# Up-layer expert gathers of a mixture layer: the one-hot matrix held in the array, 512 table columns streamed, 32x32 blocks turned by the vector engine

## The chip, the cores and the metric

The kernel runs on one core of a Trainium2 chip. The time is the device time of one launch in microseconds (us), the median of several executions. The profile is one further execution, recorded by the hardware; "span" is the time from its first to its last instruction. Engines are PE (TensorE: MATMUL, and PEld, its weight loads), DVE (VectorE), ACT (ScalarE), POOL and SP. PE holds a stationary operand and streams a moving operand past it; results go to PSUM, which is emptied ("evacuated") by DVE or ACT.

## What is computed

Eight batches (B = 8) of 1024 tokens of 128 values go through a transformer block: layer norm, attention with two heads and RMS-normalized queries and keys, a residual, then a mixture layer, and a residual. The mixture layer takes groups of 8 tokens as one row of 32x32 values, so a batch has 128 rows. Cut to the part that the change touches:

```python
def kmoe(x_flat, W_router, A, B, scale, bias, d_in1, d_in2, d_out1, d_out2, top_k):
    logits = x_flat @ W_router.T
    vals, idx = jax.lax.top_k(logits, top_k)          # top_k = 2 of 64 experts
    probs = jax.nn.softmax(vals, axis=-1)
    xs = x_flat.reshape(-1, d_in1, d_in2)
    Ag = A[idx]                                        # up: 64x32 for each row and choice
    Bg = B[idx]
    Y = jnp.einsum('nkoi,nij,nkpj->nkop', Ag, xs, Bg)
    out = jnp.einsum('nkop,nk->nop', Y, probs).reshape(-1, d_out1 * d_out2)
    return out * scale + bias

h = kmoe(x_flat, W_up, A_up, B_up, scale_up, bias_up, 32, 32, 64, 64, 2)
h = jax.nn.gelu(h, approximate=False)
y = kmoe(h, W_down, A_down, B_down, scale_down, bias_down, 64, 64, 32, 32, 2)
```

## The kernel before

One program text orders all engines. `STEADY` is a list of steps for one turn; `scores.4/1` means step `scores`, part 4, of the batch one ahead. `PROGRAM` repeats the list over the turns, so that the attention of one batch lies among the mixture layer of the batch before it. Each engine's block walks through `PROGRAM` and issues, in that order, the instructions that belong to it; engines meet only at semaphores. An instruction that waits holds up everything behind it on its engine.

The steps that matter here, for one batch:
- `scores` (32 parts, L655): two matmuls of 512 columns into one of two PSUM banks; ACT takes the exponential of it (L348). `values` (32 parts, L666): 8 matmuls, recorded as 16, that accumulate the attention output; after every eighth part DVE divides (L548, L549: "heads").
- `qkv` (8 parts, L633): the projections; ACT copies them out, DVE sums squares (`ssq`, L521). `rms`: DVE normalizes and splits queries and keys in a run of 17 instructions (L525 to L540), with ACT copies between.
- `end.0`, `end.1`: statistics and scale factors (a chain of small DVE instructions, L448 to L451) of the last layer norm of the batch before.
- `logits`, `top2.0` (DVE finds the two experts and writes the one-hot matrix `oh`), `route.0` (PE turns it, L700; DVE and ACT write it out as `ohB` and `ohA`, 64 experts by 128 rows for each of the two choices, doubled to 128 partitions because a table is stored as a high and a low half), `prob.0`, `spread.0` (the softmax weights).
- `gather_b` and `gather_a` (8 parts each, L618): a part is 32 matmuls. The stationary operand is 32 table columns (one value of p, 32 values of j), the moving operand is the one-hot matrix of 32 rows for both choices, 64 columns. Four such matmuls, for the four groups of 32 rows, write to the four 32-partition quarters of a bank: partition j within the quarter, column (choice, row). They write every eighth column, so a bank holds 8 values of p. The copy out of PSUM (L275 on DVE, L318 on ACT, taking turns: the letters of `ONE_FILL`) writes runs of 8 values into `up_b` or `up_a`, which are indexed [j, row g, choice k, p].
- `stage1` (8 parts, L733; DVE multiplies by the probabilities, L577), `stage2` (4 parts, 128 records each, L745; DVE adds the bias with L582, which writes `tokT` at a step of 256 bytes), `gelu` (ACT), `hcopy`, and then the down layer: `dlogits`, `dgather_a`, `dgather_b` (L613), `dstage1`, `dstage2`.

All these steps but `scores` and `values` share a ring of four PSUM banks. `begin` makes PE wait, before it fills a bank, until the step that used the bank four fills earlier has been evacuated. `stage1.0` also waits for the last two parts of `gather_b`, `stage2.0` for the last two of `gather_a`.

## Time and profile before

| | us |
|---|---|
| median of 3 runs (949.15 to 951.48) | 951.45 |
| the profiled execution's own time | 950.01 |
| its span | 948.2 |

PE is busy 818.1 us of the span, DVE 690.8, ACT 556.4. Turns of the list follow each other from about 120 us to about 840 us; after that only the mixture layer of the last batch is left, with no attention beside it. A busy PE is an upper bound on its work, since matmuls overlap and each is shown with its latency; how much a step costs is read from the start of a step to the start of the next. The same holds for DVE: two instructions that need nothing from each other overlap a little, so the distance of their starts is less than the duration of one.

### The profile page before, as it was taken

The page shows a single profiled execution, that of the slowest core. Times are in us where ns is not written, and L with a number is a line of the kernel's source. Part 1 is how long each engine was busy: PE and PEld are TensorE (multiplying, and loading weights), DVE is VectorE, ACT ScalarE, POOL GpSimd, SP SyncE. Part 2 cuts the span into 40 slices and gives each one's busy share as a digit, 9 for nine tenths or more (in the row PEclk, how much of TensorE's full clock was granted, in tenths as well). Part 3 has the DMA queues.
Part 4 walks back from the last instruction along what each step waited for, and adds up shares of the span by engine and source line. Part 5 has one row for each costly group of instructions (what it writes and reads, how often), then busy time and mean ns, then how long its engine had stood idle before and what let it go on. Part 6 is the DMA issues. An engine that isn't in the chain of part 4 may idle for free.

```text
span 948.2 us, 53970 instructions
## 1 busy us (share of the span) xinstructions
PE 818.1 (86%) x25120; PEld 658.6 (69%) x25120; DVE 690.8 (73%) x1927; ACT 556.4 (59%) x1063; POOL 0.2 (0%) x4
## 2 busy tenths in 40 slices
PE   3569699989999899999999899989999899967681
PEld 2436377877779677877778677867878677857581
DVE  4999767697758977797859776896859645865653
ACT  4675766557674768468664668467664647424221
POOL 0000000000000000000000000000000000000000
PEclk9788799999999999999999999999999999968885
DMA  9400000000000000000000000000000000000000
GB/s 233 146 1 2 23 4 4 3 27 3 4 27 3 26 5 4 26 27 4 4 26 9 20 4 5 26 27 4 4 27 3 4 5 26 3 3 4 26 3 24
DMA packets 4752, 19.72 MB, mean 21 GB/s; under 512 B 944, under 2 KB 1456, under 8 KB 3888
## 3 DMA queue, kind: packets, MB, share of 16 engines
q1 hardware_dynamic: 4528, 16.27, 5.5%
q8 instruction: 197, 3.23, 1.4%
q14 instruction: 27, 0.22, 0.1%
HBM read 12.08 MB, written 4.19 MB: 17 GB/s over the span
## 4 chain that ended last, share of the span: by engine, by line
PE 77%; DVE 12%; issue 7%; ACT 3%; DMA 0%; ACTq 0%; DVEq 0%
PE bank L666 13%; PE bank L655 12%; PE ring L745 7%; PE ring L733 6%; PE ring L613 6%; PE ring L769 6%; PE ring L618 6%; PE ring L785 5%; PE ring L757 4%; PE ring L633 4%; PE ring L644 2%; PE ring L679 2%; PE ring L694 1%; DVE bn L440 1%; PE ring L628 1%
## 5 line engine op out<-in xcount | busy, mean ns | idle before, releaser
L348 ACT ACTIVATE pT<-bank,shift 128x512 f32<-128x512 f32 x256 | 189.0, 777 | 125.1 <-PE bank L655 124.5
L666 PEld LDWEIGHTS bank<-vv,pT 128*64 128x64 f32 x4096 | 130.5, 139 | 33.1 <-issue 27.5
L666 PE MATMUL bank<-vv,pT 128*64 128x65 f32 x4096 | 143.9, 225 | 7.0 <-issue 6.2
L655 PE MATMUL bank<-qT,kT 128*128 128x512 f16 x256 | 100.5, 393 | 15.1 <-ACT pT L348 8.0
L655 PE MATMUL bank<-qT_swapped,kT 128*128 128x512 f16 x256 | 99.4, 388 | 2.3 <-issue 2.3
L582 DVE TENSOR_TENSOR tokT<-ring,bup 128x512 f32<-128x512 f32 x64 | 61.8, 1041 | 47.8 <-PE ring L745 47.7
L745 PE MATMUL ring<-tok,ga 32*64 32x64 f32 x4096 | 71.8, 219 | 11.7 <-issue 11.5
L745 PEld LDWEIGHTS ring<-tok,ga 32*64 32x64 f32 x4096 | 65.3, 133 | 23.8 <-issue 21.4
L318 ACT ACTIVATE ga<-ring 128x512 f32<-128x512 f32 x64 | 38.1, 603 | 72.6 <-PE ring L613 61.5
L785 PE MATMUL ring<-ga,tok 64*32 64x32 f32 x4096 | 49.9, 202 | 26.7 <-issue 23.1
L785 PEld LDWEIGHTS ring<-ga,tok 64*32 64x32 f32 x4096 | 43.8, 114 | 39.7 <-issue 37.2
L733 PE MATMUL ring<-gb,xq 32*32 32x128 f32 x2048 | 62.3, 273 | 2.0 <-issue 2.0
L769 PE MATMUL ring<-gb,tok 64*64 64x64 f32 x2048 | 63.4, 219 | 0.2 <-issue 0.2
L769 PEld LDWEIGHTS ring<-gb,tok 64*64 64x64 f32 x2048 | 61.1, 135 | 2.3 <-issue 1.1
L733 PEld LDWEIGHTS ring<-gb,xq 32*32 32x32 f32 x2048 | 57.1, 129 | 7.2 <-issue 5.9
L655 PEld LDWEIGHTS bank<-qT,kT 128*128 128x128 f16 x256 | 24.8, 97 | 47.0 <-ACT pT L348 20.0
L388 ACT ACTIVATE tokT<-tokT 128x512 f32<-128x512 f32 x64 | 37.3, 624 | 26.1 <-DVE tokT L582 25.9
L577 DVE TENSOR_TENSOR tok<-ring,pb_up 128x512 f32<-128x512 f32 x64 | 43.4, 689 | 11.0 <-PE ring L733 10.4
L318 ACT ACTIVATE gb<-ring 128x512 f32<-128x512 f32 x64 | 38.1, 611 | 22.0 <-PE ring L613 16.5
L633 PE MATMUL ring<-wqkv,xnT 128*128 128x384 f32 x128 | 50.7, 516 | 0.0
L521 DVE TENSOR_REDUCE ssq<-split 128x4 f32<-128x256 f32 x64 | 26.2, 418 | 27.9 <-ACT split L330 27.5
L757 PE MATMUL ring<-wdn,tokT 64*64 64x64 f32 x2048 | 38.3, 229 | 7.6 <-issue 4.9
(134 smaller groups left out, 1430.4 us busy)
## 6 DMA issues: line engine op xcount, KB each, us to landing
xin<-in_x SPq DMA_DIRECT2D x8, 512.0 KB, 3.2
out<-ydn SPq DMA_DIRECT2D x8, 512.0 KB, 3.0
wdn<-in_w_down SPq DMA_DIRECT2D x1, 2048.0 KB, 22.1
gb<-in_a_up SPq DMA_DIRECT2D x2, 512.0 KB, 8.7
gb<-in_b_up SPq DMA_DIRECT2D x2, 512.0 KB, 12.0
ga<-in_a_down SPq DMA_DIRECT2D x2, 512.0 KB, 14.8
ga<-in_b_down SPq DMA_DIRECT2D x2, 512.0 KB, 17.8
bdn<-in_bias_down SPq DMA_DIRECT2D x1, 512.0 KB, 22.5
```

The source lines that it names most:

```text
L318: return A.activation(dst, src, ACT.Copy)
L348: A.activation(pT[:, i % RING, :], banks[i % 2][:, :], ACT.Exp, bias=shift[:, 0:1], scale=shift[:, 1:2]).then_inc(S["probs_ready"], 1)
L582: V.tensor_tensor(hid_block(f).rearrange("q p g -> q g p"), filled(step, b, f).rearrange("q (g p) -> q g p", g=8), bup[:, :].unsqueeze(1). ...
L613: last = M(bank[G * h:G * h + G, e:BANK:4], table[:, (4 * i + e) * F1:(4 * i + e + 1) * F1], hot[:, :, G * h:G * h + G], start=True, stop= ...
L633: M(begin(step, b, i)[:, 0:3 * C], xnT[:, i * P:(i + 1) * P], wqkv[:, :], start=True, stop=True).then_inc(S["ring_filled"], 1)
L655: last = M(banks[kt % 2][:, :], kT[:, h, kt * P:(kt + 1) * P], queries[:, h, qh * BANK:(qh + 1) * BANK], start=(part == 0), stop=(part == 1))
L666: last = M(banks[2 + u % 2][G * j:G * j + G, VW * q:VW * q + VW], pT[:, i % RING, P * q + G * j:P * q + G * j + G], vv[b % 2][:, kt, h, :] ...
L733: last = M(bank[Q * c:Q * c + Q, P * r:P * r + P], xq[Q * c:Q * c + Q, :, 4 * i + r], up_b[Q * c:Q * c + Q, 4 * i + r, :, :].rearrange("q ...
L745: last = M(pair[c % 2][G * (c // 2):G * (c // 2) + G, F1 * r:F1 * r + F1], up_a[Q * c:Q * c + Q, 8 * i + r, k, :], up_t[Q * c:Q * c + Q, 8 ...
L757: last = M(ring_bank(step, b, p % 2)[to:to + G, 0:E], tokT[G * h:G * h + G, p, :], wdn[G * h:G * h + G, p, :], start=(p < 2), stop=(p >= F ...
L769: last = M(bank[G * h:G * h + G, F1 * r:F1 * r + F1], hid[G * h:G * h + G, 8 * i + r, :], dn_a[G * h:G * h + G, 8 * i + r, :], start=True, ...
L785: last = M(bank[Q * q:Q * q + Q, t % 16 * D1:t % 16 * D1 + D1], hid[G * h:G * h + G, g, k * D1:(k + 1) * D1], dn_b[G * h:G * h + G, g, k * ...
```

## The change

A part of the up gathers becomes one matmul. The stationary operand is now the one-hot matrix of one choice (128 doubled experts by 128 rows), the moving operand is 512 table columns (16 values of p by 32 of j). The bank then holds rows on the partitions and (p, j) on the columns, so it has to be turned: DVE does it with one transpose of 32x32 blocks per part, straight from PSUM into `up_a` or `up_b`. Its output goes through p outermost and row g innermost, so each value lands 512 bytes from the one before. Part i now stands for choice i % 2 and 16 values of p. All 16 parts are evacuated by DVE, none by ACT. The list `STEADY` is written in another order, and the wait for the tables moves from `logits` to the gathers (first batch only).

```diff
-            "gather_b": "AD", "gather_a": "AD", "stage1": "DD", "dgather_a": "AD", "dgather_b": "AD", "dstage1": "DD"}
-BY_TURNS = {"gather_b", "gather_a", "dgather_a", "dgather_b"}
+            "gather_b": "DD", "gather_a": "DD", "stage1": "DD", "dgather_a": "AD", "dgather_b": "AD", "dstage1": "DD"}
+BY_TURNS = {"dgather_a", "dgather_b"}
...
-            else:
-                to = (up_a if stage == "gather_a" else up_b).rearrange("q g k p -> q k g p")[:, :, :, 8 * i:8 * i + 8]
-                last = copy(to, bank.rearrange("q (k g e) -> q k g e", k=2, e=8))
...
+                elif step in ("gather_b", "gather_a"):
+                    m, k = divmod(i, 2)
+                    to = (up_a if step == "gather_a" else up_b)[:, :, k, 16 * m:16 * m + 16].rearrange("q g p -> q p g")
+                    V.transpose(to, filled(step, b, i).rearrange("q (p j) -> q p j", j=D1)).then_inc(S["ring_by_D"], 1)
...
-                    for e in range(8):
-                        for c in range(4):
-                            last = M(bank[Q * c:Q * c + Q, e:BANK:8], table[:, (8 * i + e) * D1:(8 * i + e + 1) * D1],
-                                     hot[:, :, Q * c:Q * c + Q], start=True, stop=True)
+                    m, k = divmod(i, 2)
+                    last = M(bank, hot[:, k, :], table[:, BANK * m:BANK * m + BANK], start=True, stop=True)
...
-                        pe.wait_ge(s_tabs, 4)
...
+                        pe.wait_ge(s_tabs, 2)
...
+                        pe.wait_ge(s_tabs, 4)
```

Of the list, the stretch between `route.0` and `rms.0` before and now:

```diff
-values.6/1 top2.0 values.7/1 xnT.0/2 route.0 xnT.1/2 scores.9/1 qkv.0/2 scores.10/1 gather_b.0 gather_b.1 end.1/-1 gather_b.2
-gather_b.3 scores.11/1 qkv.1/2 scores.12/1 prob.0 gather_a.0 gather_a.1 gather_a.2 qkv.2/2 qkv.3/2 gather_b.4 gather_b.5
-gather_a.3 gather_a.4 qkv.4/2 scores.13/1 scores.14/1 gather_a.5 gather_a.6 gather_b.6 gather_b.7 spread.0 qkv.5/2 qkv.6/2
-qkv.7/2 gather_a.7 stage1.0 stage1.1 stage1.2 stage1.3 stage1.4 values.8/1 values.9/1 values.10/1 values.11/1 values.12/1
+scores.8/1 route.0 prob.0 xnT.0/2 end.2/-1 xnT.1/2 values.6/1 values.7/1 gather_b.0 scores.9/1 gather_b.1 gather_a.0 qkv.0/2
+qkv.1/2 scores.10/1 gather_b.2 values.8/1 gather_b.3 scores.11/1 gather_b.4 qkv.2/2 qkv.3/2 spread.0 scores.12/1 gather_b.5
+gather_b.6 qkv.4/2 gather_b.7 values.9/1 values.10/1 scores.13/1 gather_a.1 gather_a.2 qkv.5/2 stage1.0 stage1.1 stage1.2
+gather_a.3 gather_a.4 scores.14/1 values.11/1 gather_a.5 qkv.6/2 gather_a.6 qkv.7/2 gather_a.7 values.12/1 stage1.3 stage1.4
```

On PE, where the gathers of a middle batch begin; the names are the written and the read tiles (`ring` is the PSUM ring, `bank` the attention's banks). Before, from the turning of the one-hot matrix on:

```order
L700 MATMUL ring<-cst,oh 128x128 x2
L628 MATMUL ring<-cst,xn 128x128 x4
L655 MATMUL bank<-qT,kT 128x512
L655 MATMUL bank<-qT_swapped,kT 128x512
L633 MATMUL ring<-wqkv,xnT 128x384
L655 MATMUL bank<-qT,kT 128x512
L655 MATMUL bank<-qT_swapped,kT 128x512
L618 MATMUL ring<-ohB,tab 32x64 x128
L655 MATMUL bank<-qT,kT 128x512
L655 MATMUL bank<-qT_swapped,kT 128x512
L633 MATMUL ring<-wqkv,xnT 128x384
```

Four parts stood in a row there (128 matmuls). Now, from the same place on:

```order
L697 MATMUL ring<-cst,oh 128x128 x2
L626 MATMUL ring<-cst,xn 128x128 x8
L664 MATMUL bank<-vv,pT 64x65 x16
L617 MATMUL ring<-tab,ohB 128x512
L653 MATMUL bank<-qT,kT 128x512
L653 MATMUL bank<-qT_swapped,kT 128x512
L617 MATMUL ring<-tab,ohB 128x512
L617 MATMUL ring<-tab,ohA 128x512
L631 MATMUL ring<-wqkv,xnT 128x384 x2
L653 MATMUL bank<-qT,kT 128x512
L653 MATMUL bank<-qT_swapped,kT 128x512
L617 MATMUL ring<-tab,ohB 128x512
```

The parts stand singly, with scores, projections and attention values between them.

On DVE, the end of the same stretch before, from the second half of the gathers to the products of `stage1` (`ssq` are the sums of squares, `tok` takes the products):

```order
L275 COPY ga<-ring 128x2x32x8
L521 TENSOR_REDUCE ssq<-split 128x4 x2
L275 COPY gb<-ring 128x2x32x8
L275 COPY ga<-ring 128x2x32x8
L521 TENSOR_REDUCE ssq<-split 128x4
L275 COPY ga<-ring 128x2x32x8
L275 COPY gb<-ring 128x2x32x8
L572 COPY pb_up<-ring 128x64
L521 TENSOR_REDUCE ssq<-split 128x4 x3
L275 COPY ga<-ring 128x2x32x8
L577 TENSOR_TENSOR tok<-ring,pb_up 128x512 x5
```

DVE had every second part. Now, the whole run from the first transpose to the third product:

```order
L575 STREAM_TRANSPOSE gb<-ring 128x16x32 x2
L575 STREAM_TRANSPOSE ga<-ring 128x16x32
L517 TENSOR_REDUCE ssq<-split 128x4 x2
L575 STREAM_TRANSPOSE gb<-ring 128x16x32 x3
L517 TENSOR_REDUCE ssq<-split 128x4 x2
L568 COPY pb_up<-ring 128x64
L575 STREAM_TRANSPOSE gb<-ring 128x16x32 x2
L517 TENSOR_REDUCE ssq<-split 128x4
L575 STREAM_TRANSPOSE gb<-ring 128x16x32
L575 STREAM_TRANSPOSE ga<-ring 128x16x32 x2
L517 TENSOR_REDUCE ssq<-split 128x4
L577 TENSOR_TENSOR tok<-ring,pb_up 128x512 x3
```

It has all parts, and eleven of the sixteen stand ahead of the first product. Also on DVE, what follows the writing of the one-hot matrix before:

```order
L468 TENSOR_TENSOR oh<-cst,idx 128x256
L548 RECIPROCAL rden<-bank 128x4
L549 TENSOR_TENSOR y<-bank,rden 128x4x64
L567 TENSOR_SCALAR ohB<-ring,unscale 128x256
L517 TENSOR_SCALAR xnT<-ring,gam 128x512
L521 TENSOR_REDUCE ssq<-split 128x4
L275 COPY gb<-ring 128x2x32x8
L448 TENSOR_SCALAR rv<-mv 128x8
```

And now, where the chain of twelve small instructions for the factors of `end.1` comes to its end, and what follows it:

```order
L431 SCALAR_TENSOR_TENSOR factor<-rt,rs 128x8
L447 SCALAR_TENSOR_TENSOR factor<-mv,factor 128x8
L563 TENSOR_SCALAR ohB<-ring,unscale 128x256
L469 TENSOR_SCALAR gap<-gap 128x1
L470 RECIPROCAL gap<-gap 128x1
L471 TENSOR_TENSOR prob<-gap,scl 128x1
L472 TENSOR_TENSOR prob<-gap,prob 128x1
L474 TENSOR_TENSOR spread<-cst,prob 128x2x32
L513 TENSOR_SCALAR xnT<-ring,gam 128x512
L544 RECIPROCAL rden<-bank 128x4
L545 TENSOR_TENSOR y<-bank,rden 128x4x64
```

The factors (before: behind `ohB`, among the gathers) and the probabilities now stand ahead of the first gather's evacuation.

## Rows read from the trace of the kernel before

**Rows 1.** The page: busy time of each engine, and the chain that ended last.
```profile
PE 818.1 (86%) x25120; PEld 658.6 (69%) x25120; DVE 690.8 (73%) x1927; ACT 556.4 (59%) x1063; POOL 0.2 (0%) x4
...
PE 77%; DVE 12%; issue 7%; ACT 3%; DMA 0%; ACTq 0%; DVEq 0%
```

**Rows 2.** Stretches: window, length, busy time (instructions) per engine, PE clock, DMA.
```profile
320.00:420.00 100.00, 96.22 (x3053) 78.14 (x3054) 78.12 (x212) 65.72 (x126) 0.00 (x0) 1.00 0.05 15
...
432.80:460.00 27.20, 27.03 (x827) 20.49 (x826) 19.76 (x57) 17.36 (x45) 0.00 (x0) 1.00 0.02 4
460.00:479.00 19.00, 16.86 (x670) 13.53 (x670) 13.04 (x16) 17.13 (x24) 0.00 (x0) 1.00 0.02 5
```

**Rows 3.** One line's share of such a stretch: L618, the up gathers.
```profile
320.00:420.00 100.00, 8.07 (x512) 7.19 (x512) 1.00 0.05 15
```

**Rows 4.** PE's timeline, one turn: start, length, instructions, [idle before].
```profile
432.85 0.44 PE L700 MATMUL ring<-cst,oh 128*128 128x128 f32 x2
...
435.16 1.97 PE L618 MATMUL ring<-ohB,tab 128*32 128x64 bf16 x128
...
448.14 2.18 PE L633 MATMUL ring<-wqkv,xnT 128*128 128x384 f32 x6
...
450.81 4.73 PE L733 MATMUL ring<-gb,xq 32*32 32x128 f32 x160
455.47 3.65 PE L666 MATMUL bank<-vv,pT 128*64 128x65 f32 x112
459.06 0.39 PE L655 MATMUL bank<-qT,kT 128*128 128x512 f16 x1
...
459.71 0.38 PE L655 MATMUL bank<-qT_swapped,kT 128*128 128x512 f16 x1
460.02 1.98 PE L745 MATMUL ring<-tok,ga 32*64 32x64 f32 x120
...
478.19 0.80 PE L745 MATMUL ring<-tok,ga 32*64 32x64 f32 x38 [0.62 <-issue]
```

**Rows 5.** DVE's timeline of the same turn.
```profile
432.71 0.17 DVE L548 RECIPROCAL rden<-bank 128x4 f32<-128x4 f32 x1
...
433.32 0.48 DVE L567 TENSOR_SCALAR ohB<-ring,unscale 128x256 bf16<-128x256 f32 x1
433.76 0.81 DVE L517 TENSOR_SCALAR xnT<-ring,gam 128x512 f32<-128x512 f32 x1
...
436.90 0.16 DVE L448 TENSOR_SCALAR rv<-mv 128x8 f32<-128x8 f32 x1
...
439.19 0.68 DVE L275 COPY gb<-ring 128x512 f32<-128x512 f32 x1
439.79 0.41 DVE L521 TENSOR_REDUCE ssq<-split 128x4 f32<-128x256 f32 x1
440.12 0.14 DVE L473 TENSOR_SCALAR gap<-gap 128x1 f32<-128x1 f32 x1
...
441.02 0.69 DVE L275 COPY ga<-ring 128x512 f32<-128x512 f32 x1
...
456.19 0.17 DVE L525 TENSOR_SCALAR rv<-ssq 128x32 f32<-128x32 f32 x1
...
464.81 1.92 DVE L582 TENSOR_TENSOR tokT<-ring,bup 128x512 f32<-128x512 f32 x2
466.58 0.16 DVE L548 RECIPROCAL rden<-bank 128x4 f32<-128x4 f32 x1
```

**Rows 6.** Groups by form: shapes, count | busy, mean ns | idle before, releaser.
```profile
L582 DVE TENSOR_TENSOR tokT<-ring,bup 128x512 f32<-128x512 f32 x64 | 61.8, 1041 | 47.8 <-PE ring L745 47.7
...
L577 DVE TENSOR_TENSOR tok<-ring,pb_up 128x512 f32<-128x512 f32 x64 | 43.4, 689 | 11.0 <-PE ring L733 10.4
...
L502 DVE STREAM_TRANSPOSE ydn<-ring 128x1024 f32<-128x1024 f32 x8 | 15.5, 1932 | 22.2 <-PE ring L785 22.2
...
L558 DVE STREAM_TRANSPOSE xq<-xn 128x512 f32<-128x512 f32 x16 | 10.6, 692 | 5.1 <-ACT xn L381 5.1
```

**Rows 7.** A stretch of the last batch's gathers, no attention beside them (as Rows 2).
```profile
852.00:866.00 14.00, 10.25 (x499) 9.14 (x492) 7.38 (x25) 6.17 (x12) 0.00 (x0) 0.87 0.02 5
```

More of the change, by code:

```diff
@@ L68 @@
-values.17/1 gelu.4 stage2.3 gelu.5 gelu.6 gelu.7 scores.23/1 scores.24/1 hcopy.0 values.18/1 values.19/1 values.20/1 values.21/1
-values.22/1 dlogits.0 dlogits.1 dlogits.2 scores.25/1 scores.26/1 values.23/1 values.24/1 scores.27/1 end.4/-1 oT.0/1 dlogits.3
-dlogits.4 dlogits.5 dlogits.6 hcopy.1 dlogits.7 scores.28/1 scores.29/1 hcopy.2 values.25/1 values.26/1 top2.1 values.27/1
-route.1 prob.1 scores.30/1 scores.31/1 qkT.0/2 qkT.1/2 hcopy.3 values.28/1 values.29/1 values.30/1 dgather_a.0 dgather_a.1
@@ L72 @@
[L72 to L76 removed]
+scores.4/1 norm2.2 xq.0 norm2.3 dstage2.4/-1 scores.5/1 dstage2.5/-1 xq.1 dstage2.6/-1 dstage2.7/-1 scores.6/1 xt.0 end.0/-1
@@ new lines @@
+values.21/1 values.22/1 hcopy.1 hcopy.2 values.23/1 dlogits.0 dlogits.1 dlogits.2 scores.26/1 scores.27/1 values.24/1 end.4/-1
+values.25/1 dlogits.3 dlogits.4 dlogits.5 scores.28/1 scores.29/1 dlogits.6 dlogits.7 values.26/1 values.27/1 top2.1 values.28/1
+scores.30/1 route.1 hcopy.3 scores.31/1 qkT.0/2 qkT.1/2 qkT.2/2 qkT.3/2 values.29/1 values.30/1 dgather_a.0 prob.1 dgather_b.0
+dgather_a.1 values.31/1 dgather_a.2 dgather_a.3 dgather_b.1 dgather_a.4 dgather_a.5 dgather_a.6 dgather_a.7 qkT.4/2 qkT.5/2
```

22 lines of the change are left out of this document (10 added, 12 removed).

## Prediction

> **What bounds the kernel now.** I read the page first: PE is busy 86% of the span, DVE 73%, ACT 59%, and the chain that ended last runs over PE for 77%, with 12% on DVE and 7% in "issue" [rows 1]. The whole span mixes an attention-only start, seven full turns and an end without attention, so the second view is a stretch from the middle: 96.2 of 100 us on PE, 78.1 on DVE, 65.7 on ACT, PE's clock at its full 2.4 GHz [rows 2]. There PE is the bound, and an edit is worth what it takes from PE, as long as DVE, which has 22 us per 100 to spare, does not become late. Third, the share of the changed line: the up gathers hold PE for 8.07 us of such a stretch, which contains one batch's 16 parts, so a part costs 8.07 / 16 = 0.50 us [rows 3]; four parts in a row take 1.97 [rows 4]. Fourth, one turn in order of time, between two points that exist in both orders. A is the turning of the one-hot matrix (432.85), B is the end of the last `stage2` part (478.19 + 0.80 = 478.99) [rows 4]. A to B takes 46.1 us, of which 27.2 lie ahead of the first `stage2` part (460.02). In the first piece PE is never free (27.03 of 27.20); in the second it is idle for 2.1 us of 19.0, put down to "issue" [rows 2, 4]. DVE has 7.4 and 6.0 us free in the two pieces [rows 2].
>
> **The change on PE.** Out go 16 parts x 32 matmuls a batch, in come 16 matmuls of 512 columns. The scores are matmuls of that form; four of them start between 459.06 and 459.71, so one costs 0.65 / 3 = 0.217 us [rows 4]. 16 x 0.217 = 3.5 us in place of 8.1: PE saves 4.6 us a batch, if it does not wait. The bounds are the four-in-a-row price (16 x (0.49 - 0.22) = 4.4) and the busy time, 4.6. I take 4.6.
>
> The Trainium skill speaks against this saving: "TensorEngine Tiling (Array Packing)", section When to Use Tiling, advises, where an operand has 32 columns, to make it the stationary one and run four such matmuls side by side, for up to four times the rate; that is the form which is given up. By that rule an old part is 32 x 64 / 4 = 512 columns of array time, the same as a new one, PE saves nothing, and the time is the rival of no saving below. The trace does not agree: 0.50 us against 0.217.
>
> **The change on ACT.** It loses 8 copies a batch. ACT is busy 65.7 of 100 us [rows 2] and not the bound, so I count nothing.
>
> **The change on DVE.** 8 copies a batch become 16 transposes, and no such transpose is in the trace. The nearest rows bound it. From below: a transpose of 512 values from SBUF with a dense output takes 692 ns [rows 6], like a dense copy or product (689), and a copy that is followed by independent work holds DVE for 439.79 - 439.19 = 0.60 us [rows 5]. From above: the bias add L582 reads PSUM in order and writes single values 256 bytes apart; it takes 1041 ns against 689 for the dense product L577 on the same shape. The PSUM transpose L502, whose output also goes in single steps, takes 1932 ns for 1024 values; 1932 - 1041 = 891 ns for 512 more values gives the same rate as L582 [rows 6]. So the scattered write sets the price, with or without turning. Two L582 in a row start at 464.81 and the next instruction at 466.58: 1.77 / 2 = 0.885 us each [rows 5]. The new output steps by 512 bytes, value by value, so I take 0.885 and keep 0.60 and 1.04 (no overlap with the next) as ends, and 1.2 in case 512 bytes are worse than 256. DVE's load then rises by 16 x 0.885 - 8 x 0.60 = 9.4 us a batch, some 87 of 100 us in place of 78.
>
> The Trainium skill, "SBUF — State Buffer", section Door 1: The DMA port swizzle, says that SBUF has lines of 16 bytes and that an access which goes to a new line each time pays a penalty. The rows of L582 and L502 agree with it (1041 ns, and the same rate). By that rule 512 bytes cost what 256 do, which is the value taken; the page gives no size for the penalty.
>
> **Where DVE becomes the bound.** DVE works in order, and from A on its list is nearly without a break. The twelve factor instructions now stand first: 439.19 - 436.90 = 2.3 us. Then `ohB` 0.44, the probabilities 441.02 - 440.12 = 0.9, `xnT` 0.8, one pair of heads 433.32 - 432.71 = 0.6 [rows 5], 16 transposes 14.2, eight `ssq` at 0.33 = 2.6 [rows 5], the copy of the spread weights 0.2 (an estimate from the other small instructions), five products at the copy's 0.60 = 3.0. Sum 25.0 us to the end of the fifth product; before, with 8 copies, it was 15.6 and PE was later. Then `rms`, 464.81 - 456.19 = 8.6, and the first bias add, 0.9: 34.5, with hand-overs about 35 us after A. Only then is the bank free that `stage1.5` fills, since it is the bank of `stage2.0`, four fills back. From `stage1.5` PE needs 3 x 0.93 for `stage1` (4.66 / 5 each), 4 x 0.43 for scores, two `stage2` at 2.0, one `values` part at 3.59 / 7 = 0.51 [rows 4] and 0.3 for the bank of `stage1.7`: 9.3. B comes at 44.3 us.
>
> PE's own work from A to B in the new order is route 0.3, `xnT` 1.0, 14 `values` 7.2, 15 pairs of scores 6.5, gathers 3.5, 8 `qkv` at 2.18 / 3 = 5.8, spread 0.5, 8 `stage1` 7.4, 4 `stage2` 8.0: 40.2 (route, `xnT` and spread are estimates from rows of their size) [rows 4]. So PE waits some 4 us a batch for DVE that it did not wait before, at the ring banks of the gathers and at `stage1.5`.
>
> **The sum.** The new A to B holds 14 `values` and 15 scores where the old one held 10 and 14. That work, 4 x 0.51 + 0.43 = 2.5 us, is then missing elsewhere in the turn. A batch gains 46.1 + 2.5 - 44.3 = 4.3 us if none of the 2.1 us of "issue" idling comes on top, and 2.2 if all of it does. Since the wait for DVE ends late in the stretch and what follows still issues many small matmuls, I take the lower end, 2.2. Seven batches have attention beside them: 15.4 us. The last one has not: there DVE works 7.4 of 14 us and the clock is at 0.87 of full [rows 7]; PE gets shorter by the gathers, DVE longer by the same, and I count zero, plus or minus 3. The profiled execution took 950.0 us, its span 948.2, and the median is 951.45, 0.15% above it. 950.0 - 15.4 = 934.6, rounded to **934 us**. With no issue idling on top it would be 950.0 - 7 x 4.3 = 920; with 0.95 for a transpose, 934.6 + 128 x 0.065 = 943. This case spans 920 to 943.
>
> **Rivals.**
> 1. PE stays the bound. If a transpose costs little over 0.6 us, DVE's run from A shrinks by 16 x 0.285 = 4.6 us and PE's wait is gone. Then a batch gains the full 4.6: 950.0 - 7 x 4.6 = 918 us. For it: transposes with dense output do cost 0.60 to 0.69. Against it: both scattered writes on DVE in this trace pay. Chance 0.14.
> 2. Slower: the transposes cost more than taken. Place: the same run from `top2.0` to `rms`. Every 0.1 us on a transpose is 1.6 us a batch, 12.8 us on eight. The gain is gone from 0.885 + 15.4 / 128 = 1.005 us on. At 1.04, L582's whole duration with no overlap, the time is 950.0 - 15.4 + 128 x 0.155 = 954; at 1.2 it is 975. For it: turning and scattering come together with a doubled step, and L582's idle time shows that it is mostly fed by PE, not run back to back [rows 6]. Against it: L502 joins both and keeps L582's rate. Chance 0.23.
> 3. The waits move. DVE at 87% in one fixed order is late elsewhere too, above all after `dlogits` and at the down gathers, whose order has been changed as well, and the 2.2 us are lost there: 947 to 953. Chance 0.08.
> 4. No saving on PE: the streamed part costs 0.50 like the old one (the rule on tiling). PE then needs 40.2 + 4.5 from A to B and idles as before, DVE's run hides behind it, and the time stays near 950. Against it: the scores' distance. Chance 0.03.
>
> **How the numbers follow.** The forecast has 0.52. What a measurement of this kernel can tell from no change is about 0.3%, 2.9 us. Faster than 948.6: the forecast and rival 1, 0.66. Within: rivals 3 and 4, 0.11. Slower than 954.3: rival 2, 0.23. The range goes from just below rival 1's 918 to a transpose of 1.11 in rival 2 (934.6 + 128 x 0.225 = 963): 915 to 964. It leaves out the upper half of rival 2, some 0.12, and a few hundredths below rival 1.
>
> **What would show it.** The transposes' row: about 1.04 us each, starts 0.88 apart where several are queued; 0.69 is rival 1, 1.2 rival 2. The streamed gathers about 0.22 apart. PE should wait for DVE transposes and for the bias add L582 by some 4 us a batch, and DVE should show no idle time between the factors and `rms`. A to B should be 44 to 47 us. In the middle of the run DVE should be near 87% and PE a few points below 96%. The forecast is wrong if the transposes are far from 0.89, if PE's idle time turns up after `dlogits` or at the down gathers, or if the "issue" idling grows.

## The result and the profile after

The changed kernel takes **944.26 us** (median of 20 runs, 937.36 to 950.02); the kernel before took 950.62 in the same series (943.73 to 954.56). The ratio is 0.9928, interval 0.9909 to 0.9948: 0.7% faster, 6 to 7 us. The forecast was 934.0. The sign held, and less than half of the gain came. The profiled execution took 944.4 us, its span 942.5. The page's busy times and its chain, which answer to [rows 1]:

```profile
PE 795.6 (84%) x21152; PEld 613.2 (65%) x21152; DVE 752.5 (80%) x1991; ACT 528.7 (56%) x999; POOL 0.2 (0%) x4
...
PE 63%; DVE 24%; issue 9%; ACT 3%; DMA 0%; ACTq 0%; DVEq 0%
```

TensorE lost 22.5 us of busy time, VectorE gained 61.7, and VectorE's share of the chain doubled. TensorE's mean granted clock fell as well (first before, then after; 1 is 2.4 GHz):

```profile
core 0: 948.2 us, clock 0.951
core 0: 942.5 us, clock 0.938
```

The trace has two levels, 2.4 and 1.2 GHz, so these means say that TensorE ran 2 x 0.049 x 948.2 = 93 us at 1.2 GHz before and 2 x 0.062 x 942.5 = 117 us after. It is no accident of one execution: the 20 runs of the changed kernel lie at 0.929 to 0.946, the 85 runs of the kernel before that stand beside the experiments below at 0.942 to 0.957. The stretch from the middle, window and length first, then busy time of PE, PEld, DVE, ACT and POOL, the clock and DMA (the answer to [rows 2]):

```profile
320.00:420.00 100.00, 92.89 (x2587) 71.98 (x2591) 87.00 (x243) 64.39 (x123) 0.00 (x0) 1.00 0.04 14
```

VectorE is at the 87 us that the prediction worked out. The groups by form (mean ns of one after the busy time) show the added instruction beside the two rows that priced it:

```profile
L575 DVE STREAM_TRANSPOSE ga<-ring 128x512 f32<-128x512 f32 x64 | 62.1, 1033 | 0.0
L582 DVE TENSOR_TENSOR tokT<-ring,bup 128x512 f32<-128x512 f32 x64 | 61.8, 1042 | 39.8 <-PE ring L744 39.8
L575 DVE STREAM_TRANSPOSE gb<-ring 128x512 f32<-128x512 f32 x64 | 61.6, 1040 | 0.8 <-PE ring L617 0.5
```

A transpose lasts as long as the scattered bias add, and VectorE almost never waits for one (0.8 us in all). Its timeline in the turn that starts at 428.39 (start, length):

```profile
432.94 1.92 DVE L575 STREAM_TRANSPOSE gb<-ring 128x512 f32<-128x512 f32 x2
434.71 1.03 DVE L575 STREAM_TRANSPOSE ga<-ring 128x512 f32<-128x512 f32 x1
...
436.19 2.81 DVE L575 STREAM_TRANSPOSE gb<-ring 128x512 f32<-128x512 f32 x3
438.86 0.68 DVE L517 TENSOR_REDUCE ssq<-split 128x4 f32<-128x256 f32 x2
```

The starts are (434.71 - 432.94) / 2 = 0.885 and (438.86 - 436.19) / 3 = 0.89 us apart. TensorE in the same turn (idle time ahead of an instruction in brackets):

```profile
431.61 0.38 PE L617 MATMUL ring<-tab,ohB 128*128 128x512 f16 x1 [0.88 <-ACT ohA L360]
...
432.25 0.38 PE L617 MATMUL ring<-tab,ohB 128*128 128x512 f16 x1
432.47 0.38 PE L617 MATMUL ring<-tab,ohA 128*128 128x512 f16 x1
432.69 0.81 PE L631 MATMUL ring<-wqkv,xnT 128*128 128x384 f32 x2
434.03 0.91 PE L631 MATMUL ring<-wqkv,xnT 128*128 128x384 f32 x2 [0.53 <-DVE gb L575]
...
462.31 0.39 PE L653 MATMUL bank<-qT,kT 128*128 128x512 f16 x1 [1.61 <-ACT pT L344]
```

A gather takes 0.22 us. What TensorE waits for instead stands around it: 0.88 us for the one-hot copies (which stand behind the factors of `end.1` on VectorE), 0.53 for a transpose, 1.61 for an exponential that waits on ScalarE. TensorE's waits over the whole run (us in all, times, longest), the three that matter here:

```profile
PE ring L784 <- issue: 36.5, 24, 2.5
PE bank L653 <- ACT pT L344: 14.3, 9, 7.2
...
PE ring L617 <- ACT ohA L360: 9.0, 7, 2.7
```

L784 is `dstage2`, far from the change. Its "issue" idling was less before, where its line is L785:

```profile
PE ring L785 <- issue: 23.1, 23, 2.3
```

**The turn in parts.** I take three points that both orders have: A, the turning of the first one-hot matrix (`route.0`); B, the end of the last `stage2` part; A2, the turning of the second one-hot matrix (`route.1`, in the down layer). In A2 to A lie the down gathers, `dstage1`, `dstage2` and, for the next batch, the norms, `xq` and `logits`. Three of VectorE's starts in it are given as us after A2: L507, which adds the attention to x; `xq`, the transposes of the normed tokens; and `ydn`, the transpose that takes `dstage2`'s result (L498). All are means of the second to sixth batch, read off the timelines. The rows below "after" are the experiments of the next section.

| kernel | A to B | A to A2 | A2 to A | x | xq | ydn |
|---|---|---|---|---|---|---|
| before | 44.36 | 59.33 | 45.40 | 25.53 | 35.52 | 37.96 |
| after | 45.44 | 59.01 | 45.48 | 24.69 | 35.23 | 37.19 |
| e1, old gather, new order | 49.93 | 63.90 | 44.58 | 24.70 | 34.68 | 36.50 |
| e2, new gather, old order | 49.15 | 63.63 | 47.05 | 25.53 | 36.37 | 39.03 |
| e3, dense output | 44.85 | 58.50 | 45.15 | 24.69 | 35.25 | 37.12 |
| f1, attention work put back | 45.55 | 59.07 | 45.36 | 24.70 | 35.13 | 38.16 |
| f2, `end` steps later | 43.80 | 57.98 | 45.62 | 24.72 | 35.15 | 37.15 |
| f4, half of dstage2 | 45.19 | 58.76 | 43.69 | 24.70 | 34.77 | 36.19 |
| g1, copies to ScalarE | 45.54 | 59.27 | 44.75 | 24.95 | 35.31 | 37.10 |
| g2, the same in before | 44.15 | 58.93 | 45.83 | 25.90 | 35.89 | 38.30 |
| h1, f4 and g1 | 45.21 | 58.64 | 43.95 | 24.93 | 34.93 | 36.34 |
| h2, before, cut in A2 to A | 44.41 | 58.79 | 45.48 | 25.18 | 35.16 | 37.89 |
| h3, after, cut in A2 to A | 45.52 | 58.99 | 44.44 | 24.58 | 35.00 | 36.83 |
| h4, after, cut in A to B | 45.08 | 58.62 | 45.46 | 24.69 | 35.20 | 37.07 |
| i1, short factors | 44.24 | 57.63 | 45.01 | 24.50 | 33.48 | 36.96 |
| i2, short factors, f4 | 44.39 | 58.24 | 41.45 | 24.50 | 32.81 | 34.22 |

Each is one execution, and kernels with the same text in a stretch differ by some 0.4 us in it (after, e3 and f2 in A2 to A), so a few tenths mean nothing here; the timed ratios decide beside it.

The order moved three `values` parts and one `scores` part, 1.96 us of TensorE's work, from A2 to A into A to A2. A to A2 took them up and still got shorter. A2 to A lost them and did not. The last column splits it: `ydn` started 0.77 us earlier after A2 than before (37.19 for 37.96), and from `ydn` to the next A it took 0.85 us longer (8.29 for 7.44). The clock stands beside that second piece. From `ydn` to A in the third to sixth turn of after (columns as in [rows 2], the clock third from the end):

```profile
420.74:428.39 7.65, 7.30 (x127) 6.16 (x125) 7.12 (x27) 5.68 (x13) 0.00 (x0) 1.00 0.01 2
525.04:533.68 8.64, 8.64 (x126) 7.29 (x125) 7.09 (x27) 5.91 (x13) 0.00 (x0) 0.81 0.01 4
629.56:638.82 9.26, 9.26 (x127) 7.87 (x125) 7.09 (x28) 5.92 (x13) 0.00 (x0) 0.75 0.01 4
737.63:745.89 8.26, 8.26 (x126) 6.89 (x125) 7.09 (x27) 2.85 (x5) 0.00 (x0) 0.86 0.02 4
```

The same piece in the fourth and fifth turn of before:

```profile
533.96:541.24 7.28, 7.28 (x140) 6.39 (x137) 7.00 (x26) 5.22 (x12) 0.00 (x0) 1.00 0.02 5
637.70:645.63 7.93, 7.29 (x139) 6.49 (x136) 7.16 (x28) 5.21 (x12) 0.00 (x0) 1.00 0.01 2
```

Where part of the piece ran at 1.2 GHz, TensorE was busy to the last and the piece took 8.3 to 9.3 us. In the first six turns of all 20 traces, 66 such pieces were wholly at the full clock (median 7.25 us) and 54 were not (8.27).

Whole turns, A to A, show it too. In the first four the clock was granted alike in both kernels, and a turn gained 3.15, 1.23, 0.91 and 3.10 us, 2.1 in the mean. In the fifth and sixth after ran some 7 us each at 1.2 GHz and before none, and the turns lost 0.75 and 3.32. The clock does not explain all of the sixth: there `ydn` itself came 2.1 us later, behind a longer `dstage2`, and it came as late in f1 (39.3 us after A2), whose clock was full up to there.

### The profile page after: what moved, and what is told of

It reads as the page before. It is cut to its first block, busy times and chain, and to the rows that moved or that the text cites. A ratio compares the mean times of both kernels' runs of the same rounds, so it can differ in the third digit from the quotient of the medians.

```text
span 942.5 us, 46048 instructions
## 1 busy us (share of the span) xinstructions
PE 795.6 (84%) x21152; PEld 613.2 (65%) x21152; DVE 752.5 (80%) x1991; ACT 528.7 (56%) x999; POOL 0.2 (0%) x4
## 4 chain that ended last, share of the span: by engine, by line
PE 63%; DVE 24%; issue 9%; ACT 3%; DMA 0%; ACTq 0%; DVEq 0%
PE bank L664 9%; PE bank L653 9%; PE ring L732 6%; PE ring L613 6%; PE ring L784 5%; PE ring L744 5%; PE ring L756 4%; PE ring L631 4%; PE ring L768 4%; PE ring L617 2%; PE ring L642 2%; DVE tok L589 2%; DVE gb L575 2%; PE ring L677 2%; PE ring L691 2%
## 5 line engine op out<-in xcount | busy, mean ns | idle before, releaser
L344 ACT ACTIVATE pT<-bank,shift 128x512 f32<-128x512 f32 x256 | 191.0, 775 | 143.1 <-PE bank L653 142.1
L664 PEld LDWEIGHTS bank<-vv,pT 128*64 128x64 f32 x4096 | 134.7, 141 | 37.3 <-issue 29.7
L664 PE MATMUL bank<-vv,pT 128*64 128x65 f32 x4096 | 151.4, 228 | 1.7 <-issue 1.6
L784 PE MATMUL ring<-ga,tok 64*32 64x32 f32 x4096 | 49.6, 202 | 40.2 <-issue 36.5
L784 PEld LDWEIGHTS ring<-ga,tok 64*32 64x32 f32 x4096 | 43.6, 113 | 55.2 <-issue 54.1
L744 PE MATMUL ring<-tok,ga 32*64 32x64 f32 x4096 | 69.7, 219 | 8.1 <-issue 7.1
L732 PE MATMUL ring<-gb,xq 32*32 32x128 f32 x2048 | 63.6, 275 | 3.4 <-DVE gb L575 1.7
L575 DVE STREAM_TRANSPOSE gb<-ring 128x512 f32<-128x512 f32 x64 | 61.6, 1040 | 0.8 <-PE ring L617 0.5
L575 DVE STREAM_TRANSPOSE ga<-ring 128x512 f32<-128x512 f32 x64 | 62.1, 1033 | 0.0
L631 PE MATMUL ring<-wqkv,xnT 128*128 128x384 f32 x128 | 52.8, 517 | 2.7 <-DVE gb L575 2.6
L384 ACT ACTIVATE tokT<-tokT 128x512 f32<-128x512 f32 x64 | 36.7, 622 | 32.5 <-DVE tokT L582 31.9
L314 ACT ACTIVATE ga<-ring 128x512 f32<-128x512 f32 x32 | 19.1, 596 | 47.0 <-PE ring L613 47.0
L314 ACT ACTIVATE split<-qk 128x1024 f16<-128x1024 f32 x24 | 24.5, 1051 | 33.7 <-DVE qk L526 23.0
## 6 DMA issues: line engine op xcount, KB each, us to landing
wdn<-in_w_down SPq DMA_DIRECT2D x1, 2048.0 KB, 23.1
gb<-in_b_up SPq DMA_DIRECT2D x2, 512.0 KB, 12.5
```

The source lines that it names most:

```text
L314: return A.activation(dst, src, ACT.Copy)
L344: A.activation(pT[:, i % RING, :], banks[i % 2][:, :], ACT.Exp, bias=shift[:, 0:1], scale=shift[:, 1:2]).then_inc(S["probs_ready"], 1)
L575: V.transpose(to, filled(step, b, i).rearrange("q (p j) -> q p j", j=D1)).then_inc(S["ring_by_D"], 1)
L631: M(begin(step, b, i)[:, 0:3 * C], xnT[:, i * P:(i + 1) * P], wqkv[:, :], start=True, stop=True).then_inc(S["ring_filled"], 1)
L664: last = M(banks[2 + u % 2][G * j:G * j + G, VW * q:VW * q + VW], pT[:, i % RING, P * q + G * j:P * q + G * j + G], vv[b % 2][:, kt, h, :] ...
L732: last = M(bank[Q * c:Q * c + Q, P * r:P * r + P], xq[Q * c:Q * c + Q, :, 4 * i + r], up_b[Q * c:Q * c + Q, 4 * i + r, :, :].rearrange("q ...
```

## The experiments

The kernels ran on several chips. Each ratio is to runs of the kernel before on the same chip; after's own ratio, 0.9928, is the yardstick. Across chips it is a rough one: h1, which is f4 with one more edit, has a ratio 1% above f4's on another chip, though its time is only 0.3% longer. Comparisons on one chip are safer: e1 to e4, f1 to f4, g1 to g4, h1 to h4, and i1 with i2.

**e1, e2: the two halves of the change.** e1 is the kernel before, gathers and copies included, in the new order; e2 is the new gathers in the old order:

```diff
# e1: before, with
-STEADY = <old list>
+STEADY = <new list>
# e2: after, with
-STEADY = <new list>
+STEADY = <old list>
```

> The kernel before with the new order of steps, and the gathers as they were. Theory (the gather form and the order are worth something only together: PE saves 4.6 us a batch in the gathers, and the new order spreads the transposes so that DVE keeps up): PE has its 4.6 us a batch back to do, the order gains nothing by itself and has less to fill the PE stalls at the last matmul stage of the down layer; about 952 to 960 us. Rival (the order alone is the gain): 944.

> The changed kernel with the old order of steps. Theory: the run of transposes on DVE is as long as in the changed kernel (some 35 us from the turning of the one-hot matrix to the fill of stage1.5), but PE has less to do beside it, so the first half of a turn gets about 1 us longer than before, the second half stays; 950 to 960 us. Rival (the order hardly matters, the cheaper matmuls do): at most 944.

e1 took 974.57 us, ratio 1.0278 (1.0241 to 1.0315); e2 took 985.52, ratio 1.0381 (1.0341 to 1.0421). Both halves alone are slower, by more than the pair gains and by more than either expectation allowed. In the new order the gather's form is worth 1.0278 - 0.9928 = 3.5%, 33 us or 4.7 a batch over seven, and by the table 63.90 - 59.01 = 4.9 us from A to A2: the 4.6 of the prediction. In the old order the new gathers stand in rows, and TensorE waits for the ring to be emptied:

```profile
PE ring L617 <- DVE gb L575: 22.5, 20, 2.8
```

So the order is not free. It is dear in itself and is paid for spreading the gathers out to VectorE's pace. (Part of e2's loss may be the clock, the lowest of all here: 0.918 to 0.933 in its six runs.)

**e3, e4: what the scattered output costs.** In e3 the transposes write densely and the experts' values land in the wrong places; in e4 the whole layout of `up_b` and `up_a` is turned, so that the dense output is right and TensorE reads both tiles at a step of 128 bytes:

```diff
# e4
+        up_b, up_a = [a[:, :].rearrange("q (k p g) -> q g k p", g=Q, k=2) for a in (gb, ga)]
...
-                    to = (up_a if step == "gather_a" else up_b)[:, :, k, 16 * m:16 * m + 16].rearrange("q g p -> q p g")
+                    to = (ga if step == "gather_a" else gb)[:, BANK * i:BANK * i + BANK].rearrange("q (p g) -> q p g", g=Q)
```

> The changed kernel, but every transpose writes its 512 values in a row, so that the gathered experts lie in the wrong places; all else as it was. Theory: a transpose falls from 1.04 to 0.69 us (0.885 to 0.60 from start to start), the run on DVE gets 4.6 us a batch shorter, the waits of PE for it go, and the time falls to 920 to 935 us; 935 if a part comes back as idling with nothing waited for at the last matmul stage. Rival (DVE's run is not what holds PE): 941 to 945.

> The changed kernel with the gathered experts stored [choice, p, row] in place of [row, choice, p]: the transposes write in a row, and it is stage1 (moving operand, 128-byte steps) and stage2 (stationary operand, 128-byte steps) that read in steps. Theory: the transposes cost as in the run with dense, misplaced writes; if PE's reads in steps cost nothing, the time is that run's (920 to 935). Rival (PE pays for steps as DVE does, about 1.7 times): stage1 goes from 0.93 to 1.3 us or more a part and the time is 950 or more.

e3: 932.74 us, 0.9838 (0.9801 to 0.9874). A transpose drops from 1.04 to 0.69 us:

```profile
L575 DVE STREAM_TRANSPOSE ga<-ring 128x512 f32<-128x512 f32 x64 | 42.5, 693 | 3.8 <-PE ring L617 3.8
```

So the scattered write costs some 0.9% of the kernel. (1.04 for 0.69 is 1.5 times, not the 1.7 that e4's expectation gives as VectorE's price.) VectorE's busy time from A to A2 fell by 3.2 us a batch (48.64 to 45.47) and the middle turns by 0.8; most of the gain lies in the last two batches, where A to A2 is 51.8 and 44.0 us in place of 55.1 and 49.8 and little attention is left to fill waits. e4: 1019.62 us, 1.0744 (1.0705 to 1.0783). The transposes are as fast as in e3, and `stage1` and `stage2` pay. First after, then e4 (there `stage2` is L745 and `stage1` L733):

```profile
L744 PE MATMUL ring<-tok,ga 32*64 32x64 f32 x4096 | 69.7, 219 | 8.1 <-issue 7.1 <-DVE ga L575 0.7
L732 PE MATMUL ring<-gb,xq 32*32 32x128 f32 x2048 | 63.6, 275 | 3.4 <-DVE gb L575 1.7 <-issue 1.2 <-DVE ga L575 0.5
```

```profile
L745 PE MATMUL ring<-tok,ga 32*64 32x64 f32 x4096 | 119.5, 270 | 0.0
L733 PE MATMUL ring<-gb,xq 32*32 32x128 f32 x2048 | 117.6, 393 | 1.1 <-DVE gb L576 0.8 <-DVE ga L576 0.2
```

Of the two places tried for the scatter, the 128 transposes are the cheaper.

**f1 to f4: idling in `dstage2`, and VectorE's list ahead of the gathers.** f1 puts `values.0`, `scores.6`, `values.1` and `xt.0` back between the parts of `dstage2`; f2 takes `end.1` (2.3 us of factors) and `end.2` from ahead of the gathers; f3 has both; f4 leaves out half of `dstage2`'s products:

```diff
# f1
-xq.1 dstage2.6/-1 dstage2.7/-1 scores.6/1 xt.0 end.0/-1 xt.1 norm1.2/2 norm1.3/2 values.0/1 values.1/1
+xq.1 xt.0 scores.6/1 values.0/1 dstage2.6/-1 values.1/1 dstage2.7/-1 end.0/-1 xt.1 norm1.2/2 norm1.3/2
# f2
-values.4/1 end.1/-1 values.5/1 scores.8/1 route.0 prob.0 xnT.0/2 end.2/-1 xnT.1/2
+values.4/1 values.5/1 scores.8/1 route.0 prob.0 xnT.0/2 xnT.1/2
...
+stage1.7 end.1/-1 gelu.0 gelu.1 gelu.2 scores.20/1 scores.21/1 stage2.2 scores.22/1 end.2/-1
# f4, in dstage2
-                        for k in range(2):
+                        for k in range(1):
```

> The changed kernel with the fourth of a turn's attention work that the new order took out of the down stage-2 run put back there (values.0, scores.6, values.1 and xt.0 stand between two parts of dstage2 again); all else as after. Theory (the run of 128 small products of dstage2 is fed at the rate at which TensorE gets its instructions, and its 'issue' idling of 36.5 us in all can hide the filler): the stretch from the second one-hot turning to the next first one comes to 43 to 44 us (45.5 in after), 935 to 940 us in all, 'issue' idling before dstage2 back at some 25 us. Rival (VectorE's chain of norms and the down stages sets that stretch, or the idling only moves elsewhere): 942 to 946 us.

> The changed kernel with the attention's closing steps end.1 and end.2, of which VectorE does 2.3 us of factors each ahead of the one-hot copies, moved behind the last stage-1 part and behind stage2.2. Theory (between the one-hot turning and the last stage-1 parts VectorE sets the end, so that work taken off it there comes back on the path): up to 2.3 us a turn less, 926 to 940 us, the waits for ohA (9.0 us) gone. Rival (the wait is set by ScalarE's norm and the probabilities, which stand behind the same products): 943 to 947 us.

> The changed kernel with both moves, that of the filler and that of end.1 and end.2. If both theories hold the gains add: 922 to 935 us. If only the filler's holds: 935 to 940 us. If neither: 942 to 948 us.

> The changed kernel with half of the down stage-2 products left out (only the first of the two halves of the contraction, 64 in place of 128 matmuls a batch; the sums are incomplete). TensorE's own work falls by some 3 to 4 us a batch there. Theory (the rate of its instructions holds dstage2 up): the stretch from the second turning to the next first one loses 4 us a batch or more, idling included, 905 to 915 us in all. Rival (VectorE's chain beside it, norms and the key and query casts, sets that stretch): VectorE had been waiting only 0.6 us for dstage2 there, so 0.6 us a batch, 937 to 942 us.

f1: 943.62 us, 0.9968 (0.9946 to 0.999), no better than after. `dstage2`'s idling fell as expected:

```profile
PE ring L784 <- issue: 24.7, 23, 2.3
```

But the stretch stayed at 45.4: with the filler among its parts `dstage2` ended later (`ydn` at 38.16 for 37.19), and the piece from `ydn` to A got shorter by as much (7.20 for 8.29, at the full clock in all of these turns). So the idling is not time in which filler comes free, and its theory fell. f2: **935.29 us**, 0.9889 (0.9855 to 0.9924), 8 us under f1 on the same chip. A to B lost 1.64 us for 2.3 us taken off VectorE, and the waits of the gathers for `ohA` fell from 9.0 to 1.5 us: here VectorE does set the end. f3: 934.89, 0.9878 (0.9846 to 0.9911), f2's gain and nothing for the filler. f4 (it halves the 512 recorded matmuls of a batch, not the 128 of its expectation): 919.59, 0.9707 (0.9664 to 0.9749), between its two expectations: 1.8 us less from A2 to A, though TensorE had lost 1.6 us of busy time and 4.1 of "issue" idling there; 3.9 us of waits for other engines (0.1 in after) came in its place.

**g1 to g4: copies from VectorE to ScalarE.** The four copies of `dgather_b` (0.69 us each) that VectorE makes in a batch go to ScalarE: g1 from after, g2 from before, g3 from f2, and g4 is g3 with VectorE's part of `xnT` given away too:

```diff
-"dgather_a": "AD", "dgather_b": "AD"
+"dgather_a": "AD", "dgather_b": "AA"
```

> The changed kernel with the four copies of 0.69 us a batch that VectorE makes for the second down gather (half of them) given to ScalarE; all values and the order stay. VectorE's busy time between the second one-hot turning and the next first one falls from 39.9 to some 37.1 us a batch, TensorE's stays. Theory (VectorE, which works through that stretch without a gap, sets it): 45.5 us becomes 43 to 44 us, 925 to 934 us in all. Rival (TensorE and its instruction supply set it): 45 us or more, 941 to 947 us.

> The kernel before with the same four copies a batch given to ScalarE. Theory that VectorE set this stretch in the kernel before already (so that attention work moved out of it gave nothing back): 45.4 us becomes 43.5 to 44.5 us, 932 to 942 us in all. The reading of the prediction (TensorE set it): no change, 945 to 951 us.

> Candidate: the changed kernel with end.1 and end.2 moved behind the last stage-1 part (as in the run with late end steps, 935 us) and the four copies given to ScalarE. If VectorE sets both stretches the gains add: 915 to 926 us. If only the first move tells: 932 to 937 us.

> As the candidate, and the one scaled copy of xnT a batch (0.69 us) that VectorE makes between the one-hot turning and the first transposes given to ScalarE too. Theory (VectorE's run from the turning to the last stage-1 part sets the end): 0.5 to 0.7 us a batch less than the candidate, 911 to 922 us. Rival (ScalarE, which makes the probabilities there, takes its place): the candidate's time or up to 5 us more.

g1: 940.49 us, 0.9935 (0.9914 to 0.9955); g2: 944.55, 0.9983 (0.9964 to 1.0002); g3: 934.96, 0.988 (0.9859 to 0.9901); g4: 934.7, 0.9879 (0.9851 to 0.9906). None gains on its parent. VectorE's busy time from A2 to A fell by 2.1 us a batch, and the addition of x came no earlier (24.95 for 24.69): the relief lies ahead of it. VectorE then waits longer for the down gathers (11.5 us for 6.8 over the run, at L271's copies into `gb`) and, at the addition itself, for `y` from ScalarE, which now has the copies to make (8.6 us for 2.7). So the theory that VectorE alone sets that stretch found no support, but this part of its list was a poor place to try it.

**h1 to h4: is TensorE's work there worth anything, and is it both engines?** h1 is f4 with g1's copies. h2 to h4 leave out 28 small matmuls, 1.8 us, of four `values` parts: h2 and h3 between A2 and A, in before and after, h4 between A and B:

```diff
                         for j in range(2):
+                            if i in (4, 5, 6, 28) and (q, j) != (3, 1):   # h3: (3, 4, 5, 30); h4: (9, 10, 11, 12)
+                                continue
```

> The changed kernel with half of the down stage-2 products left out (as in the run with half of them) and, besides, the four copies of the second down gather given to ScalarE. Alone the first brought the stretch from the second one-hot turning to the next first one from 45.5 to 43.7 us, the second to 44.7 (and in another pair of kernels brought nothing). Theory (TensorE and VectorE hold the stretch together, so that each gain alone is stopped by the other): 41 to 42.3 us, 902 to 911 us in all. Rival (a third chain, over ScalarE, stops both): 43 to 44 us, 915 to 921 us.

> The kernel before with 28 of the 32 small matmuls of four values parts left out in each batch (values.4, 5, 6 and 28, which stand between the second one-hot turning and the next first one; those sums are incomplete): 28 x 0.064 = 1.8 us less of TensorE a batch, as much as the credit's values. The prediction's reading (TensorE sets that stretch): 1.8 us a turn, 931 to 936 us in all. Theory (the stretch is held by VectorE as well): 0.8 us a turn or less, 940 to 947 us.

> The changed kernel with as many matmuls left out in the same stretch (of values.3, 4, 5 and 30). TensorE sets it: 1.8 us a turn, 927 to 932 us. VectorE holds it as well: 0.8 us a turn or less, 936 to 943 us.

> The changed kernel with as many matmuls left out between the first one-hot turning and the third stage-1 part (of values.9, 10, 11 and 12). If VectorE's run sets the end there, as the prediction has it, the time to the end of stage 2 stays at 45.4 us but for 0.5 us, 939 to 944 us in all, and the waits of TensorE and its loads for transposes grow. If TensorE sets it: 1.8 us a turn, 927 to 932 us.

h2: 943.46 us, ratio 1.0044 (1.0024 to 1.0064). Work left out of A2 to A in the kernel before is worth nothing, at the same clock (0.950 for 0.952, medians). h3: 935.28, 0.9953 (0.9935 to 0.9971), and h4: 937.25, 0.9969 (0.9948 to 0.9991): no better than after's 0.9928, but the changed kernel was not run on that chip, where the kernel before took 939.17 us, less than in any other series. A gain of a few us is not excluded for these two; h3's profile shows 1.0 us less from A2 to A. h1: 922.47, 0.9805 (0.9776 to 0.9833), no better than f4, so the copies are no bound even with `dstage2` halved. That fits its rival, a third chain, and also that the copies are the wrong part of VectorE's list.

**i1, i2: the run of norms itself.** In every version VectorE adds x some 24.5 to 25 us after A2 (25.5 in the old order), then works with hardly a break through the statistics and factors of `norm2` and `norm1` to `xq`, some 10.5 us later. i1 shortens the factors, i2 does so with half of `dstage2` left out:

```diff
-                rsqrt(T, factor[:, slot, 0, :])
+                rsqrt(T, factor[:, slot, 0, :], (2,))      # one Newton step in place of three
```

> The changed kernel with one Newton step in place of three in the factors of each layer norm (six instructions of some 0.2 us, 1.2 us, left out of each of four runs of factors a batch; the norms are a little less exact). Theory (VectorE's run from the addition of x to xq and TensorE's dstage2 end together, each within 1 to 2 us of the other): xq comes 2.4 us earlier, 32.8 us after the second turning, but the transpose behind it then waits for dstage2, and the stretch falls by no more than 1 us, to 44.5 to 45.3; with some 0.9 us from the shorter end.1 ahead of the gathers, 928 to 938 us. Rival (VectorE's run alone): 2.4 to 3.6 us there, 912 to 922 us in all.

> The same with half of dstage2's products left out as well. Theory (the two end together): now both are gone, xq at 32.4 and the transpose at once behind it, so the stretch loses 1.8 and 2.4 us, 41 to 42 us long, 893 to 905 us in all. Rival (a third chain stops it near 43.7 us): 909 to 918 us.

i1: 929.18 us, 0.9805 (0.9767 to 0.9843). i2: 891.58, 0.9396 (0.9361 to 0.9432). From A2 to A: after 45.48, i1 45.01, f4 43.69, i2 41.45. Alone the two edits bring 0.5 and 1.8 us, together 4.0, as the theory had it; the whole of i2 came out a little below its range of 893 to 905. The clock has a part in these means: in the five turns TensorE ran 17.0 us at 1.2 GHz in after, 13.6 in i1, 20.5 in f4 and 3.4 in i2. The second and third turn are free of that in after, i1 and i2 (in f4 it falls behind the end of `dstage2`), and there `ydn` starts 36.5 and 36.8 us after A2 in after, 36.7 and 35.7 in i1, 36.5 in both in f4, and 34.1 in both in i2: still little from one edit and over 2 us from both. VectorE's timelines from x to the next one-hot matrix show how one waits for the other. After:

```profile
512.63 1.21 DVE L507 TENSOR_TENSOR x<-xin,y 128x1024 f32<-128x1024 f32 x1
...
523.18 1.30 DVE L554 STREAM_TRANSPOSE xq<-xn 128x512 f32<-128x512 f32 x2
525.04 1.97 DVE L498 STREAM_TRANSPOSE ydn<-ring 128x1024 f32<-128x1024 f32 x1 [0.57 <-PE ring L784]
527.05 1.23 DVE L501 TENSOR_TENSOR ydn<-ydn,bdn 128x1024 f32<-128x1024 f32 x1
531.90 0.22 DVE L452 COPY lg<-ring 128x64 f32<-128x64 f32 x1 [1.27 <-PE ring L691]
```

i1:

```profile
503.92 1.21 DVE L507 TENSOR_TENSOR x<-xin,y 128x1024 f32<-128x1024 f32 x1
512.87 0.70 DVE L554 STREAM_TRANSPOSE xq<-xn 128x512 f32<-128x512 f32 x1
...
516.40 1.96 DVE L498 STREAM_TRANSPOSE ydn<-ring 128x1024 f32<-128x1024 f32 x1 [1.82 <-PE ring L784]
```

i2:

```profile
492.95 1.21 DVE L507 TENSOR_TENSOR x<-xin,y 128x1024 f32<-128x1024 f32 x1
501.32 1.30 DVE L554 STREAM_TRANSPOSE xq<-xn 128x512 f32<-128x512 f32 x2
502.55 1.92 DVE L498 STREAM_TRANSPOSE ydn<-ring 128x1024 f32<-128x1024 f32 x1
```

After: VectorE comes to `ydn` 0.57 us before `dstage2` is done. i1: it comes earlier and waits 1.82 us. i2: `dstage2` is done first, and there is no wait. From x to `ydn` it is 12.4 us, 12.5, and 9.6. So VectorE's run of norms and TensorE's `dstage2` meet at this transpose: in after within 0.6 us of each other in the second to fifth turn, and with `dstage2` 1.6 us behind in the first and sixth. That settles the stretch up to `ydn`: two runs end together, one on each engine. What follows, VectorE's bias and statistics and TensorE's `logits`, has little room on either engine. At the full clock VectorE waits 0.03 to 0.33 us for the `logits` in after, so VectorE sets the end. In the turn shown, where the clock was 0.81, it waits 1.27 (the line at 531.90), and in the next two 1.89 and 0.89: there TensorE does.

**The best version** is f3 (934.89 us, 0.9878), level with f2, g3 and g4 within their intervals. By the ratios that is 0.5% ahead of the changed kernel, and 0.9% ahead of f1, which is no better than the changed kernel, on the same chip.

## Why the prediction was right or wrong

**The gather on TensorE: right.** A gather takes 0.22 us, and the form is worth 4.7 to 4.9 us a batch by e1 in place of 4.6. The Trainium skill's rule on tiling ("TensorEngine Tiling (Array Packing)", section When to Use Tiling) would have given no saving; e1 against after disagrees with it by 3.5% of the time. (The old form also wrote every eighth column of a bank; no run separates that from the tiling.)

**The transposes: right.** 1.033 to 1.040 us long, 0.885 apart. That the scattered write sets the price, which the Trainium skill's "SBUF — State Buffer", section Door 1: The DMA port swizzle, says in kind, is shown by e3: 0.69 with a dense output. Rivals 1 and 2, which needed another price, are out.

**VectorE as the new bound from A to B: right.** Work taken off VectorE shortens it (f2: 1.64 us for 2.3; i1: 1.2 for the 1.2 of `end.1`'s factors), work taken off TensorE hardly does (h4: 0.4 for 1.8). TensorE's waits there are some 2.3 us a batch for other engines, less than the 4 forecast, plus 0.7 of "issue".

**The level of A to B: wrong, and it cancelled by luck.** I read one turn, 46.1 us; over the first seven batches the mean is 44.44, and that turn is the longest of them. The forecast put 46.4 after it (44.3 and the 2.1 of issue), and the mean is 44.60. One level is 1.7 us too high and the other 1.8, and two errors of like size leave the difference nearly right, 0.3 forecast and 0.16 measured.

**The credit: this is the step that failed.** "That work, 4 x 0.51 + 0.43 = 2.5 us, is then missing elsewhere in the turn." From B to the next A the mean over the seven turns fell from 59.97 to 58.82, by 1.15 and not 2.5; in the five middle turns A2 to A did not fall at all. The gain of a turn was forecast as 2.5 - 0.3 = 2.2 and came as 1.15 - 0.16 = 1.0, and seven turns of that, 6.9 us, less 0.8 for a later first A and 0.35 in the last batch, are the 5.7 us between the spans. The credit took two things for granted: that TensorE sets the rest of the turn, because the stretch of 100 us had it at 96% [rows 2], and that TensorE keeps its clock, for which the sum has no term in the seven turns.

The first does not hold: h2 left 1.8 us out there in the kernel before and got nothing. i1 and i2 show why. The moved parts stood around and behind `dstage2`; `ydn` comes when VectorE's norms and `dstage2` have both ended, and behind it VectorE's bias, statistics and top-2 set the end while the clock is full. Of the 1.96 us that were to come back from A2 to A, 0.77 had come by `ydn`.

The second does not hold either: those 0.77 were lost again between `ydn` and A, nearly all of it in the fourth to sixth turn, where TensorE ran part of the piece at 1.2 GHz. Ahead of it TensorE had idled more than before in `dstage2` (the 36.5 us for 23.1). What the clock costs over the whole run can only be estimated: among the 20 runs of the changed kernel the time falls by 0.52 us for each thousandth of mean clock (a straight line through them, correlation -0.75), and in the five series of the kernel before by 0.3 to 0.75. From 0.951 to 0.938 that is some 7 us (13 x 0.52), of the 10 that are missing between 934.0 and 944.26. No run held the clock fixed, and longer waits may lower the clock as well as the other way round, so how much of the 10 us is the clock and how much is work that was in VectorE's shadow stays open.

**The last batch: right.** Counted at zero, plus or minus 3; it got longer by 0.35 us, at a mean clock of 0.72 in place of 0.76. (The sum, 934.6, was written down as 934 where it rounds to 935; nothing hangs on it.)

**Signs to watch.** 87% on VectorE and TensorE below 96% came as foretold, and so did one of the signs of failure: "issue" idling grew from 23.1 to 36.5 us at `dstage2`. f1 took most of that away at no gain, because `dstage2` then ended later: the idling marks the place and is not by itself what the turn lost. Rival 3, with a chance of 0.08, had VectorE late after `dlogits` and at the down gathers. It was not late there: `x`, behind those gathers, came 0.84 us earlier (24.69 for 25.53), the loss lies further on, and the time is outside rival 3's 947 to 953.

**Still open.** The share of the clock, as said. Why `dstage2` lasts 12 us in some turns and 15 in others of the same trace, which moves the gain of a single turn by more than the 2.2 us in question, was not tried. Nor was any edit that speeds `dstage2` without leaving work out.

## What to carry to other kernels

A busy share of 96% over a whole turn does not say that the engine sets every part of it: before work that moves out of a stretch is counted as gain there, find the instruction at which the stretch ends and ask which engines arrive at it last. Where two arrive together, as here, edits to one alone show 0.5 and 1.8 us and both together 4.0, so a null result of one edit alone proves little. Compare the granted clock of the two kernels before a missing gain is put down to waits: here it fell by 13 thousandths in the kernel with less work for TensorE. And when a change makes an instruction dearer on a second engine, the order around it is part of the change: here both halves alone were 3 to 4% slower, and the pair 0.7% faster.
